# Slot attention: TensorE's projection of a later piece placed ahead of a step's row transpositions

**Profiler page.** One profiled execution on the slowest core, in us unless ns is written; L12 is line 12 of the kernel. 1 busy time (PEld: TensorE's weight loads), 2 busy tenths in 40 slices (PEclk: granted clock), 3 DMA queues, 4 the chain that ended last, 5 costly groups with the idle time before them and its releaser, 6 DMA issues. The chain is left out here.

```text
span 1980.6 us, 27011 instructions
## 1 busy us (share of the span) xinstructions
PE 1623.0 (82%) x8688; PEld 1210.7 (61%) x8688; DVE 1247.5 (63%) x2654; ACT 903.2 (46%) x2136; POOL 603.1 (30%) x725
## 2 busy tenths in 40 slices
PE   5447879887888788878887877797999877879998
PEld 2225667666776677667766774575666535756665
DVE  4266888888888888888888842344444313654442
ACT  3545666566656665666556633541222222222221
POOL 0072475447644764476447600220000000000000
PEclk9678999999999999999999888898999887979999
DMA  1600010100010000000100003710000010000000
GB/s 56 227 22 1 19 30 20 30 22 28 19 30 22 27 20 29 22 27 20 30 23 25 12 8 109 198 64 0 0 0 0 1 38 1 1 1 0 0 0 22
DMA packets 63897, 59.62 MB, mean 30 GB/s; under 512 B 12513, under 2 KB 58146, under 8 KB 62498
## 3 DMA queue, kind: packets, MB, share of 16 engines
q1 hardware_dynamic: 63778, 58.34, 9.8%
HBM read 40.50 MB, written 17.83 MB: 29 GB/s over the span
## 5 line engine op out<-in xcount | busy, mean ns | idle before, releaser
L664 DVE SCALAR_TENSOR_TENSOR gsa_raw<-gsa_pieceT,gsa_taps,gsa_raw 128x1022 f32<-128x1022 f32 (+2 forms) x192 | 290.3, 1512 | 14.4 <-ACT gsa_raw L538 14.0
L390 PE MATMUL gsa_V<-hT,gsa_weights 128*128 128x512 f32 x512 | 244.9, 623 | 62.1 <-DMA gsa_weights<-in_L_attn_a_Ww 27.0
L1321 PE MATMUL ffn_ps_up<-w_up,ffn_hc 128*128 128x512 f32 x512 | 236.3, 606 | 0.0
L493 PE MATMUL gsa_UR<-const,gsa_PT 128*128 128x128 f32 x736 | 112.2, 311 | 126.7 <-DVE gsa_PT L751 126.7
L390 PEld LDWEIGHTS gsa_V<-hT,gsa_weights 128*128 128x128 f32 x512 | 96.7, 199 | 172.0 <-issue 137.8
L493 PEld LDWEIGHTS gsa_UR<-const,gsa_PT 128*128 128x128 f32 x736 | 96.4, 161 | 135.2 <-DVE gsa_PT L751 135.2
L1387 ACT ACTIVATE ffn_tg<-ffn_ps_up 128x512 f32<-128x512 f32 x64 | 38.2, 598 | 298.0 <-PE ffn_ps_up L1321 298.0
L840 POOL TENSOR_TENSOR gsa_F<-gsa_sum 128x512 f32<-128x512 f32 x32 | 51.7, 1614 | 385.1 <-DVE gsa_sum L717 385.1
L1321 PEld LDWEIGHTS ffn_ps_up<-w_up,ffn_hc 128*128 128x128 f32 x512 | 94.1, 194 | 100.1 <-issue 100.1
L628 ACT ACTIVATE gsa_a<-gsa_UR,gsa_bias 128x128 f32<-128x128 f32 x128 | 45.9, 363 | 239.0 <-DVE gsa_bias L770 239.0
L1464 DVE SCALAR_TENSOR_TENSOR ffn_sg<-ffn_tg,ffn_ps_up 128x512 f32<-128x512 f32 x64 | 44.0, 687 | 143.1 <-ACT ffn_tg L1387 143.1
(11 more groups left out here) (266 smaller groups left out, 3995.0 us busy)
## 6 DMA issues: line engine op xcount, KB each, us to landing
n_scratch<-decay_n SPq DMA_DIRECT2D x16, 512.0 KB, 4.9
gsa_sum<-n_scratch SPq DMA_DIRECT2D x16, 512.0 KB, 3.8
o_scratch<-gsa_o SPq DMA_DIRECT2D x64, 128.0 KB, 2.0
gate_o<-o_scratch SPq DMA_DIRECT2D x8, 1024.0 KB, 5.3
gsa_weights<-in_L_attn_a_Wq SPq DMA_DIRECT2D x16, 128.0 KB, 2.4
gsa_weights<-in_L_attn_a_Wk SPq DMA_DIRECT2D x16, 128.0 KB, 2.4
gsa_weights<-in_L_attn_a_Wv SPq DMA_DIRECT2D x16, 128.0 KB, 2.5
gsa_weights<-in_L_attn_a_Ww SPq DMA_DIRECT2D x16, 128.0 KB, 2.8
```

What stands on the lines that cost most here:

```text
L390: last = nc.tensor.matmul(V[:, x], weights[:, hp, names.index(order[p]), k, :], hT[:, k, x * T:(x + 1) * T], start=k == 0, stop=k == KC - 1)
L493: last = nc.tensor.matmul(UR[:, 0, b, :], PT[:, x, b, :], ident, is_transpose=True, start=x == 0, stop=x == parts - 1)
L664: nc.vector.scalar_tensor_tensor(raw[:, p % 2, :, back:T], pieceT[:, p % 2, :, 0:T - back], taps[:, hp, j, KW - 1 - back:KW - back], raw[: ...
L1321: last = nc.tensor.matmul(ps_up[:, q % 2, c * EQ // 2:(c + 1) * EQ // 2, :], hc[:, par, k], W["up"][:, k, q * EQ + c * EQ // 2:q * EQ + (c ...
```

**Starting point.**

| | us |
|---|---|
| median of 3 | 1982.9 (1981.39 to 1983.15) |
| profiled execution | 1982.47, span 1980.6 |
| TensorE busy | 1623.0 (82%) |
| VectorE busy | 1247.5 (63%) |
| ScalarE busy | 903.2 (46%) |
| GpSimd busy | 603.1 (30%) |
| between 300 and 600 us (slot attention) | PE 254.84, DVE 259.32, ACT 186.97, POOL 164.29 of 300; granted clock 0.95 |

**Task.**

```python
q, k, v = short_conv(h @ Wq, cq), short_conv(h @ Wk, ck), short_conv(h @ Wv, cv)
w = l2norm(short_conv(h @ Ww, cv))
g, beta = log_sigmoid(h @ Wf1 @ Wf2), sigmoid(h @ Wb)
def step(Sk, Sv):                                   # one token
    gt, bw = exp(g_t), b_t * w_t
    Sk = Sk * gt + outer(k_t, bw)
    Sv = Sv * gt + outer(bw, v_t)
    a = softmax(q_t @ Sk * SCALE)
    return a @ Sv
```

**Modification.** The projection of a step's piece leaves its place behind the transposed weights (pe_T) and stands ahead of the wait for VectorE's factors and the row transpositions (pe_R). The two halves of V are awaited for the current step's factors instead of the next one's; the transpositions into V then wait for one evacuated piece more. ScalarE evacuates the piece ahead of the exponential instead of near the end of its step. The amount of work is the same.

```diff
@@ pe_step
             if nxt:
                 pe_rows(pe, *nxt)
+            if piece:
+                pe_project(pe, *piece, 2 * s)
             pe.wait_ge(S["dve_prod"], s + 1)
@@
             if nxt:
-                pieces = NP * (h + 1) + n + 3
+                pieces = NP * (h + 1) + n + 4
                 if isinstance(h, int):
                     pieces = min(pieces, NP * H)
                 pe_XR(pe, *nxt, pieces)
@@
             last.then_inc(S["pe_T"], 1)
-            if piece:
-                pe_project(pe, *piece, 2 * s + 2)
             if nxt and nxt[1] < NC - 1:
                 pe_Xend(pe, *nxt[:3])
@@ act_step
             if nxt:
                 act_rows(act, *nxt)
+            if piece:
+                act_piece(act, *piece)
             act.wait_ge(S["dve_bias"], s + 1)
@@
                 act_Xend(act, *nxt[:2])
-            if piece:
-                act_piece(act, *piece)
             if prev:
```

**Estimate beforehand.** The prediction took one loop through TensorE, ScalarE and VectorE to bound the steps. Its terms, about 7.5 to 8.5 us per head in 14 heads, gave about +110 us, taken down to +100: 2083 us, range 2040 to 2120.

**Effect.** Change in run time: +9.3%.

| kernel | median us | ratio to before (95% interval) |
|---|---|---|
| before | 1982.14 (1976.61 to 1983.15) | 1 |
| after | 2165.74 (2159.52 to 2169.92) | 1.0932 (1.0902 to 1.0962) |

The change makes the kernel 184 us slower. The prediction had 2083, at most 2120.

The account below looks back on a forecast made before the run.

Parts of the forecast that it names:

- it saves almost nothing: Projection's old place, ahead of the output: taking it out saves almost nothing, as the output still waits for VectorE's last factor.
- The projection in the loop: Between next scores and row transpositions: costs its 3.60 us length less the idle there, 7.5 to 8.5 us per head.
- Into n = 1, +4.4: Step into n = 1: new head's weights land about 713.2, so row transpositions start at 716.8 instead of 712.40, +4.4 us.
- Into n = 2, +1.8: Step into n = 2: idle ahead of the row transpositions is similar to the 1.43 us of n = 1, so +1.8 us.
- into n = 0, +2.4: Step into n = 0: no idle ahead of the row transpositions, about +3.3 us, less about 1 for quicker ones of n = 3.
- The credit of about 1 us: Row transpositions of n = 3, slow after idle, get the projection ahead of them: about 1 us off the term into n = 0.
- Into n = 3, nothing, at best -2: Step into n = 3: the 5.87 us idle ahead of the row transpositions swallows the projection, 0, at best -2 us.
- ScalarE's move costs nothing: ScalarE's evacuation ahead of the exponential: costs nothing, since ScalarE waits for the bias there anyway.
- the way to a faster kernel: Rival: projection fills idle, ScalarE relieved of a 1.02 us evacuation releases VectorE's factors earlier; about 1945 us, faster 4%.
- A little off for less contention of VectorE with GpSimd: VectorE works in the new wait and contention with GpSimd may shrink: about +110 us taken down to +100.

**Why the prediction was wrong.**

The direction came out as forecast, but for the most part by another cause than the forecast one. Below, a step's loop is cut into three stretches, each summed over the four steps of a head and averaged over 12 heads: row maximum to output, output and scores, and from the end of the scores to the next row maximum, where the projection stands now. 14 heads project.

- **The main cause, and the step that failed.** The prediction took the projection out of its old place at no cost ("it saves almost nothing"), since the output waits for VectorE's factors with or without it. It put at nothing what an idle TensorE does to the matmuls behind the gap. In step n = 3 TensorE is idle ahead of the output for 3.99 us; its granted clock reads 0.50 for the scores behind it, and their first two groups take 1.81 and 1.17 us instead of 1.00 and 0.66. Output and scores together grew from 18.67 to 27.81 us a head, and 14 x 9.14 us are 128 of the 184 us. With the same matmuls issued once more in that gap and their results discarded, the stretch went back to 18.64 us and the kernel took 2073.8 us instead of 2165.7. These 92 us are net, as the wait for the new head's weights then shows. The Trainium skill, TensorE: Matmul & The Clock Gate, Part 1, says that the half rate is the default and activity releases it; by that rule a removed filler slows the work behind it, and the trace agrees (0.50 behind the open gap; 1.00 before the change, with the projection in the gap). The sign was in the trace of the kernel before: row transpositions of 2.82 us instead of 1.53 after 5.87 us of idle. I read it there as a gain to come, and did not ask where the change opens a gap of its own.
- **The projection in the loop costs its length less the idle time it fills: 7.5 to 8.5 us a head, about +110 us, taken down to +100.** The stretch that holds it grew by 2.71 us a head, 38 us. By steps it is +2.00 into n = 1, +1.28 into n = 2, -3.92 into n = 3 and +3.35 into n = 0. The idea holds for n = 2 and n = 0; the terms for n = 1 and n = 3 missed. (The forecast's own terms add up to 8.6, or to 6.6 with the -2 for n = 3.) With the discarded matmuls in the gap a head took 6.8 us more than before and the kernel 90 us more, close to the forecast +100. That is partly luck: +5.63 and -3.32 stand where +4.4 and 0 to -2 were forecast.
- **Into n = 1, +4.4, of which about 2.2 a wait for the new weights (713.2 less 710.98).** The whole step measured +4.24, but of other parts: 1.97 of slow scores and 2.00 in the stretch with the projection. The weights' wait is 1.2 us in all between 250 and 1350 us: the slow scores hold TensorE until the load has landed. Loading the weights two steps earlier gave 2161.1 us, about 5 less and within the spread. With the discarded matmuls the wait is real, 24.0 us in 12 heads. So the wait that the term names belongs to a kernel that the change did not produce, and there the whole step grew by 5.63 us.
- **Into n = 2, +1.8, and into n = 0, +2.4.** The whole steps measured +4.46 and +4.91; the clock's part, the longer scores, is 2.64 and 1.76 of that. The credit of about 1 us for quicker row transpositions of n = 3 was real (1.47 instead of 2.82 us), but it falls ahead of the row maximum of n = 3 and so into that step.
- **Into n = 3, nothing, at best -2.** The whole step measured -0.58: the stretch with the projection gave 3.92 back, and the slow scores took 2.77. Most of the idle of 5.87 us ahead of the row transpositions was the time of VectorE's three copies of 8 elements, 4.7 us before and 0.5 us after. Before, the third copy ends at 745.73 us and GpSimd's product beside it at 745.70; after, GpSimd's product has ended at 856.39, ahead of the copies at 857.38.
- **ScalarE's move costs nothing: supported by one step of the trace.** There its evacuation runs from 824.80 to 825.82 us, and the bias that the exponential waits for is ready at 827.52. The move was not tried alone. Nor did it release VectorE's factors earlier, which was the way to a faster kernel: row maximum to output went from 30.68 to 31.84 us a head.
- **A little off for less contention of VectorE with GpSimd.** It came out mixed: the three copies gained 4.26 us a head, while the convolution's operations went from 1512 to 1672 ns in the mean, 31 us in all. What of that the kernel's time shows was not tested.
- **The range.** Its upper end, 2120, lies 138 us above the kernel before and holds no term for the clock, whose stretch alone is 128 us.

**What to carry to other kernels.**

Work of TensorE that seems to fill a wait for nothing may be what holds its clock: before moving it, find the gap that opens in its old place and price the critical matmuls behind it at both levels, from rows of the same operation. If a move must leave a gap, a run with discarded matmuls in it shows whether the clock is at work; for its size compare the stretch behind the gap and not only the whole time, as quicker scores lay bare other waits (128 us in the stretch, 92 in the total). And a piece that starts earlier in the loop brings its own inputs forward too, here a weight load whose wait shows only once the rest is quick.

**What was not expected of the hardware.**

- In some heads the clock falls in step n = 0 while TensorE still works, a little behind the sixteen matmuls of one column (L398, 1.84 us). Stretches of the kernel after:

```profile
806.00:808.00 2.00, 2.00 (x20) 2.00 (x20) 0.87 (x4) 1.89 (x6) 0.00 (x0) 1.00 0.00 0
808.00:809.00 1.00, 1.00 (x9) 1.00 (x9) 0.00 (x0) 0.00 (x0) 0.00 (x0) 0.77 0.00 0
809.00:811.00 2.00, 1.55 (x7) 0.90 (x5) 0.90 (x6) 1.68 (x5) 0.00 (x0) 0.50 0.00 0
```

  The kernel before has the same in two heads: the projection, which stood a little behind these matmuls, takes 4.64 us at 307.60 and 4.80 at 966.05 instead of 3.60. Its twelve other heads between 237 and 1100 us have 3.60 us there. Why the heads differ stays open.
- Copies of 8 elements a partition take 0.15 to 0.17 us alone and up to 2.3 us beside GpSimd's products, ending within 0.03 us of them (724.87 and 724.85, 727.17 and 727.14 us). The Trainium skill, SBUF — State Buffer, Who interferes with whom, calls the port pair of the two engines an exclusive lock held for the whole instruction; the rows agree. It made one step's length swing by 2.75 us when the weights were loaded earlier.
